# Expert results scattered with addition into two arrays of token sums, in place of one row for each token and choice

**Trace summary.** One profiled execution on the slowest core, in us unless ns is written; L12 is line 12 of the kernel. 1 busy time (PEld: TensorE's weight loads), 2 busy tenths in 40 slices (PEclk: granted clock), 3 DMA queues, 4 the chain that ended last, 5 costly groups with the idle time before them and its releaser, 6 DMA issues.

```text
span 452.8 us, 10414 instructions
## 1 busy us (share of the span) xinstructions
PE 364.6 (81%) x2750; PEld 268.1 (59%) x2751; DVE 264.7 (58%) x878; ACT 227.5 (50%) x580; POOL 237.0 (52%) x420
## 2 busy tenths in 40 slices
PE   1689889898898998979887669999989989998400
PEld 1567556565566665545665457787777877786200
DVE  3245865669976989752566424454445444453886
ACT  1222577776667766544641336565556655561100
POOL 1011225465357765877777416776767576864000
PEclk9998999999999999965978969999999999999655
DMA  8833410000012211222225744444454444501995
GB/s 248 322 133 136 137 59 22 25 21 20 20 33 87 73 61 48 87 82 77 78 104 179 247 124 138 149 149 139 128 162 150 137 146 155 160 23 39 329 358 201
DMA packets 35239, 56.44 MB, mean 125 GB/s; under 512 B 6969, under 2 KB 26240, under 8 KB 35200
## 3 DMA queue, kind: packets, MB, share of 16 engines
q1 hardware_dynamic: 28288, 38.13, 26.6%
q0 software_dynamic: 6912, 17.84, 10.9%
HBM read 32.36 MB, written 24.53 MB: 126 GB/s over the span
## 4 chain that ended last, share of the span: by engine, by line
PE 62%; DVE 14%; issue 8%; ACT 7%; DMA 4%; POOL 3%; SPq 1%; POOLq 0%; DVEq 0%; ACTq 0%
PE bank L1526 16%; PE bank L1542 8%; PE bank L1516 4%; PE bank L1253 4%; PE bank L1293 4%; PE bank L1424 4%; ACT scratch L1117 3%; PE bank L1278 3%; DMA w_f<-results_by_token 2%; PE bank L1387 2%; PE bank L1535 2%; PE bank L1301 2%; DVE mx L692 2%; DVE w_f L981 2%; ACT ot L1135 2%
## 5 line engine op out<-in xcount | busy, mean ns | idle before, releaser
L596 POOL DMA_INDIRECT results_by_token<-scratch,isel x80 | 78.5, 981 | 50.4 <-DVE scratch L973 28.3
L1167 ACT ACTIVATE qt<-bank,mod_cols 128x128 f32<-128x128 f32 x160 | 64.5, 454 | 53.6 <-PE bank L1516 52.9
L1526 PE MATMUL bank<-w_f,qt 128*128 x320 | 84.8, 388 | 1.3 <-ACT qt L1167 0.7
L567 POOL DMA_INDIRECT tokens_by_expert<-zrow,idx x64 | 63.5, 993 | 18.2 <-issue 16.6
L959 DVE TENSOR_TENSOR qt<-qt,bank 128x128 f32<-128x128 f32 x80 | 23.0, 288 | 79.0 <-ACT qt L1175 79.0
L1526 PEld LDWEIGHTS bank<-w_f,qt 128*128 128x128 f32 x320 | 55.5, 194 | 7.7 <-issue 2.5
L535 POOL TENSOR_TENSOR qk_s<-scratch 128x320 f32<-128x320 f32 x16 | 14.3, 897 | 64.4 <-DVE scratch L875 58.6
L1542 PE MATMUL bank<-w_f,qt 128*128 x160 | 47.9, 382 | 0.0
L692 DVE TENSOR_REDUCE mx<-bank 128x4 f32<-128x512 f32 x64 | 39.7, 683 | 9.7 <-PE bank L1253 9.3
L1516 PE MATMUL bank<-cf_s,xt 128*128 128x128 f32 x160 | 31.6, 281 | 11.7 <-issue 11.7
L973 DVE TENSOR_SCALAR scratch<-bank,wsel 128x256 f32<-128x256 f32 x80 | 38.0, 474 | 0.4 <-PE bank L1542 0.3
(11 more groups left out here) (194 smaller groups left out, 739.2 us busy)
## 6 DMA issues: line engine op xcount, KB each, us to landing
xt<-tokens_by_expert SPq DMA_DIRECT2D x80, 144.0 KB, 2.1
w_f<-results_by_token SPq DMA_DIRECT2D x16, 512.0 KB, 5.2
w_f<-in_wbig SPq DMA_DIRECT2D x16, 432.0 KB, 5.2
tokens_by_expert<-zpad SPq DMA_DIRECT2D x17, 144.0 KB
x_all<-in_x SPq DMA_DIRECT2D x16, 128.0 KB, 3.3
out<-x_all SPq DMA_DIRECT2D x16, 128.0 KB, 3.4
results_by_token<-scratch,isel POOLq DMA_INDIRECT x80
scratch<-in_wmod SPq DMA_DIRECT2D x2, 512.0 KB, 6.6
```

What stands on the lines that cost most here:

```text
L567: g.indirect_dma_start(out=z_dram, out_offset=bass.IndirectOffsetOnAxis(ap=idx[:, n, k:k + 1], axis=0), in_=zrow[:, n, :], in_offset=None) ...
L596: g.indirect_dma_start(out=y_dram, out_offset=bass.IndirectOffsetOnAxis(ap=isel[:, i:i + 1], axis=0), in_=fy[:, i % 4, :], in_offset=None, ...
L1167: a.activation(ht[:, i, k, :], banks[BK_FT + i][:, P * k:P * (k + 1)], ACT.Identity, bias=mod_cols[:, k:k + 1], scale=mod_cols[:, 2 + k:3 ...
L1526: last = mm(banks[BK_FG + i][:, 0:2 * F], ht[:, i, k, :], w_f[:, bass.ds(offs[0][t.d % UN] + (2 * GU + 2 * F * k), 2 * F)], start=(k == 0) ...
```

**Old kernel.**

| what | value |
|---|---|
| median of 3 runs (lowest, highest) | 455.38 us (451.94, 456.32) |
| profiled execution: own time, span | 454.61 us, 452.8 us |
| busy: TensorE, VectorE, ScalarE, GpSimd | 364.6, 264.7, 227.5, 237.0 us |
| mean granted TensorE clock | 0.925 |
| mean DMA rate over the span | 125 GB/s |

**Reference program.**

```python
topk_weight, topk_idx = _route(hidden, gate_weight, bias)        # 4 of 16 experts a token
topk_weight = topk_weight / (topk_weight.sum(-1, keepdims=True) + 1e-20)
weight_matrix = (one_hot(topk_idx) * (2.5 * topk_weight)[..., None]).sum(1)
g = jnp.einsum('th,nfh->ntf', hidden, gate_w)
u = jnp.einsum('th,nfh->ntf', hidden, up_w)
routed = jnp.einsum('ntf,nhf,tn->th', silu(g) * u, down_w, weight_matrix)
out = routed + _swiglu(hidden, sh_gate_w, sh_up_w, sh_down_w)
x = x + gb * out
```

**Patch.** Each token now has one row in each of two DRAM arrays of sums, one for the even tiles and one for the odd ones. The scatter of a tile adds its rows in memory to the array of its parity, and waits for the landing of the scatter two tiles before, which went to the same array; the first six scatters of all wait for the arrays to be cleared (a scatter at tile u runs in turn u + 4, and the wait begins with turn 6). SyncE clears both arrays with 32 stores of 128 KB during attention. The routed row holds one place (the token's number) for all experts in place of 16, so the row is 273 floats wide in place of 288, and VectorE no longer computes those places. The end loads two rows a token, two loads of 128 KB into eight rotating buffers, and adds them in one step before the step to the residual.

```diff
-ZW = D + 2 * NE
+ZW = D + NE + 1
+YS = 8
-    y_dram = nc.dram_tensor("results_by_token", (S * TOPK, D), F32, kind="Internal").ap()
+    y_sums = [nc.dram_tensor(f"sums_by_token{i}", (S, D), F32, kind="Internal").ap() for i in range(2)]
...
-        yc = w_f[:, 0:4 * TOPK * D].rearrange("p (s n) -> p s n", s=4)
+        yc = w_f[:, 0:YS * 2 * D].rearrange("p (s n) -> p s n", s=YS)
...
+                if j >= 2:
+                    if j == 2:
+                        sp.wait_ge(s_ones, ONES)
+                    for i in range(2):
+                        t = 2 * (j - 2) + i
+                        if t < 2 * NT:
+                            sp.dma_start(y_sums[t // NT][P * (t % NT):P * (t % NT + 1), :], zpad[:, 0:D]).then_inc(s_yz, 16)
...
-            for t in range(4):
-                sp.dma_start(yc[:, t, :], y_dram[TOPK * P * t:TOPK * P * (t + 1), :].rearrange("(p k) d -> p (k d)", k=TOPK)).then_inc(s_yl[t], 16)
+            def sums_load(t):
+                for i in range(2):
+                    sp.dma_start(yc[:, t % YS, D * i:D * (i + 1)], y_sums[i][P * t:P * (t + 1), :]).then_inc(s_yl[t % YS], 16)
+
+            for t in range(YS):
+                sums_load(t)
             for t in range(NT):
                 sp.wait_ge(s_c3, t + 1)
                 sp.dma_start(out[P * t:P * (t + 1), :], x_all[:, t, :]).then_inc(s_out, 16)
-                if t + 4 < NT:
-                    n = t + 4
-                    sp.dma_start(yc[:, t % 4, :], y_dram[TOPK * P * n:TOPK * P * (n + 1), :].rearrange("(p k) d -> p (k d)", k=TOPK)).then_inc(s_yl[t % 4], 16)
+                if t + YS < NT:
+                    sums_load(t + YS)
...
-                    g.tensor_copy(isel[:, i:i + 1], xt[:, i, bass.ds(e + (D + NE), 1)]).then_inc(s_fx, 1)
+                    g.tensor_copy(isel[:, i:i + 1], xt[:, i, D + NE:ZW]).then_inc(s_fx, 1)
...
-                    g.indirect_dma_start(out=y_dram, out_offset=bass.IndirectOffsetOnAxis(ap=isel[:, i:i + 1], axis=0),
-                                         in_=fy[:, i % 4, :], in_offset=None, bounds_check=S * TOPK - 1,
-                                         oob_is_err=False).then_inc(s_fys[i % 4], 16)
+                    if j >= 6:
+                        pool.wait_ge(s_fys[(i - 2) % 4], turn(u + (-2), 4, 16, 16))
+                    else:
+                        pool.wait_ge(s_yz, 16 * 2 * NT)
+                    g.indirect_dma_start(out=y_sums[i % 2], out_offset=bass.IndirectOffsetOnAxis(ap=isel[:, i:i + 1], axis=0),
+                                         in_=fy[:, i % 4, :], in_offset=None, bounds_check=S - 1, oob_is_err=False,
+                                         compute_op=ALU.add).then_inc(s_fys[i % 4], 16)
...
-                dve.wait_ge(s_msk, b + 1)
-                link(v.tensor_tensor_scan(place, cf_s[:, C_SEG:C_SEG + rb * NE], msk[:, n:n + rb, :].rearrange("p t e -> p (t e)"),
-                                          0.0, ALU.mult, ALU.add))
-                link(v.tensor_tensor(zrow[:, n:n + rb, D + NE:ZW], E3(place), bc(cf_s[:, C_TOK + n:C_TOK + n + rb], 2, NE), ALU.add))
...
-                v.tensor_tensor(y_[:, 0:2 * D], y_[:, 0:2 * D], y_[:, 2 * D:4 * D], ALU.add).then_inc(s_c1, 1)
+                v.tensor_tensor(y_[:, 0:D], y_[:, 0:D], y_[:, D:2 * D], ALU.add).then_inc(s_c1, 1)
                 dve.wait_ge(s_c1, t + 1)
-                v.tensor_tensor(y_[:, 0:D], y_[:, 0:D], y_[:, D:2 * D], ALU.add).then_inc(s_c2, 1)
-                dve.wait_ge(s_c2, t + 1)
                 v.tensor_tensor(x_all[:, t, :], x_all[:, t, :], y_[:, 0:D], ALU.add).then_inc(s_c3, 1)
```

More of the change, by code:

```diff
@@ L289, in build @@
         s_fys = [sem(f"tile_stored{i}") for i in range(4)]
-        s_yl = [sem(f"results_loaded{i}") for i in range(4)]
+        s_yz = sem("sums_cleared")
+        s_yl = [sem(f"results_loaded{i}") for i in range(YS)]
         s_c1 = sem("results_halved")
-        s_c2 = sem("results_summed")
         s_c3 = sem("tokens_done")
@@ L307, in build @@
         HW = RBM * NE
-        r_bufs = sb("r_bufs", [P, 7 * HW])
+        r_bufs = sb("r_bufs", [P, 6 * HW])
         gtmp = sb("gtmp", [P, RBM * 28])
@@ L327, in build @@
         isel = sb("isel", [P, UN], I32)
-        yc = w_f[:, 0:4 * TOPK * D].rearrange("p (s n) -> p s n", s=4)
+        yc = w_f[:, 0:YS * 2 * D].rearrange("p (s n) -> p s n", s=YS)
         MOD_STEPS, COPY_STEPS, WO_STEPS, COL_STEPS, SETUP_STEPS = 6, 9, 14, 19, 23
-        ONES = 12
+        ONES = 13
         block = ctx.enter_context(nc.Block())
@@ L630, in _ @@
             v.tensor_copy(cb_s[:], cb_stage).then_inc(s_ones, 1)
+            v.tensor_copy(zrow[:, :, D + NE], cf_s[:, C_TOK:C_TOK + NT]).then_inc(s_ones, 1)
             dve.wait_ge(s_su_act, 1)
@@ L698, in buffers @@
             def buffers(rb):
-                return (r_bufs[:, HW * i:HW * i + rb * NE] for i in range(7))
+                return (r_bufs[:, HW * i:HW * i + rb * NE] for i in range(6))
             def link(ins):
@@ L706, in route_scores @@
                 n, rb = BATCHES[b]
-                sc, ch, mk, rep, wgt, tmp, place = buffers(rb)
+                sc, ch, mk, rep, wgt, tmp = buffers(rb)
                 dve.wait_ge(s_rexp, n + rb)
@@ L978, in add_routed @@
             def add_routed(t):
-                y_ = yc[:, t % 4, :]
-                dve.wait_ge(s_yl[t % 4], 16 * (t // 4) + 16)
-                v.tensor_tensor(y_[:, 0:2 * D], y_[:, 0:2 * D], y_[:, 2 * D:4 * D], ALU.add).then_inc(s_c1, 1)
+                y_ = yc[:, t % YS, :]
+                dve.wait_ge(s_yl[t % YS], 32 * (t // YS) + 32)
+                v.tensor_tensor(y_[:, 0:D], y_[:, 0:D], y_[:, D:2 * D], ALU.add).then_inc(s_c1, 1)
                 dve.wait_ge(s_c1, t + 1)
-                v.tensor_tensor(y_[:, 0:D], y_[:, 0:D], y_[:, D:2 * D], ALU.add).then_inc(s_c2, 1)
-                dve.wait_ge(s_c2, t + 1)
                 v.tensor_tensor(x_all[:, t, :], x_all[:, t, :], y_[:, 0:D], ALU.add).then_inc(s_c3, 1)
@@ L1572, in _consts @@
     p = np.arange(P)
-    cf[:, C_TOK:C_TOK + NT] = (np.arange(NT)[None, :] * P + p[:, None]) * TOPK - 1
+    cf[:, C_TOK:C_TOK + NT] = np.arange(NT)[None, :] * P + p[:, None]
     cf[:, C_P], cf[:, C_PB], cf[:, C_ONE] = p, p * P, 1
```

**Forecast.** The prediction took TensorE to bound the loop and transfers the end, with VectorE the end's limit after the change. 455.4 - 10 (shorter end) + 0.7 (later last landing) gave about 446 us, 8 times in 10 between 440 and 471.

**Outcome.** The kernel now needs 7.1% more time.

The changed kernel takes 487.23 us against 455.04 us, a ratio of 1.071 (95% interval 1.066 to 1.076): 32 us slower. The profiled execution has a span of 484.6 us.

The account below looks back on a forecast made before the run.

Parts of the forecast that it names:

- What bounds the loop: Loop of tiles: bound by TensorE, busy 122.29 of 132 us, at 1.63 us a tile.
- The room for the addition: Scatters in the loop: two periods, 3.26 us, less 2.12 plain, leave 1.1 us; the addition needs 0.5 to 1 us.
- GpSimd's time: Scatters in the loop: 0.98 us of a plain scatter's 2.12 us are on GpSimd; the loop keeps its pace.
- the sentence on the other side: Loop: adding scatter takes 4.2 us, wait sets 2.1 us a tile, 24 us lost, about 470; slower by over 1%: 0.32.
- The forecast of about 10 us: End: 4.2 MB less to load is 11.7 us at 359 GB/s; VectorE becomes the limit, about 10 us kept.
- Routing and clearing at nothing: Before the loop: places dropped from routing and 32 clearing stores, spread over attention with idle DMA, change the time by nothing.

**Why the prediction was wrong.**

The prediction was 446 us, faster; measured were 487.23 us against 455.04. The main cause of the loss is the adding scatter, by two limits that lie close above each other in the loop of 80 tiles. Each scatter waits for the landing of the one two tiles before, and an adding scatter lands so late that this wait sets the pace at 2.32 us a tile; with four arrays, where the wait is not needed, the kernel took 464.23 us, 23 us less (it read only two of them at the end and so left out half of each sum). Below that wait, GpSimd needs 1.57 us for an adding scatter in place of 0.98, so that it can't go below 2.05 us a tile; with the addition taken out and the wait kept, so that the sums are lost, the kernel took 441.59 us, another 22.6 us less. Of the loop's 42.4 us, 183.63 to 161.20 is the wait (22.4 us) and 161.20 to 142.16 the longer work on GpSimd (19.0 us). The wait costs this only because the landing behind it is late: with the plain scatter the same wait held GpSimd up for 2.0 us in all.

- **What bounds the loop.** The prediction held TensorE to be its limit, at 1.63 us a tile. That was right for the kernel before. It overlooked how near the second limit lay: GpSimd's shortest distance of two scatters was 1.45 us, so 0.18 us more on each scatter was enough to make GpSimd the limit. The addition brought 0.59.
- **The room for the addition: the step that failed.** The prediction gave a scatter two periods, 3.26 us, took 2.12 us for a plain one and estimated 0.5 to 1 us for reading and adding, 2.6 to 3.1 us in all; no row stood behind that estimate. For a scatter at the end of the loop, with no tile load beside it, it fits: the last one of all landed after 2.69 us in place of 2.12, and nine of the last ten after 2.7. But in the loop an adding scatter lands after 3.8 to 3.9 us, and a plain one, with the addition out, after 2.5; the 2.12 us came from the last scatter of all and is not that of the loop. That the tile loads beside it make the difference is suggested by this, not tried by itself; two scatters that start 2.6 and 4.8 us after the last load was issued still took 3.7 and 3.9 us. And between the event that releases GpSimd and the start of the next scatter pass about 0.8 us, which the sum left out altogether. The timeline before showed them: VectorE's multiplication ended 0.78 us before the scatter that took its rows. So a plain scatter with 2.5 + 0.8 = 3.3 us already fills the two periods, and the 1.1 us of room was not there. With the measured terms, (3.9 + 0.8) / 2 = 2.35 us a tile, against 2.32 measured.
- **GpSimd's time.** The sum kept 0.98 us for a scatter. That a scatter might take more time on GpSimd stood only in the sentence on the other side, as one of two ways to a pace of 2.1 us and 470 us. The true pace was slower still, 2.32 us, because both happened and the wait came out above GpSimd's own pace of 2.05.
- **Why it takes GpSimd and the queue longer.** An adding scatter sends 144 packets where a plain one sends 48, because each row of 1 KB goes in a packet of its own and no longer four to a packet, and the packets of the 80 scatters take 78.0 us of all 16 DMA engines in place of 23.1. That GpSimd's longer time is spent on writing them is inferred from 1.57 against 0.98 us, and was not tried by itself. Waiting behind earlier scatters of tiles is not the reason: the first one, with none before it, took 1.63 us.
- **Why the wait can't simply go.** The Trainium skill, page "DMA: Bandwidth & Descriptors", section on rules for kernel authors, says that an accumulating transfer reads its destination and writes it later, and that another write in between is lost, so one waits for the earlier one's semaphore. No run here shows a lost addition, since none left two additions in flight on one array. Four arrays do without the wait on GpSimd, since VectorE already waits for the landing of four tiles before when it refills a buffer; but a kernel that keeps the whole sum would then have to load all four arrays at the end, and that was not measured.
- **The end.** The forecast of about 10 us came out: the end fell from 38.76 to 28.32 us, and with the addition taken out the change gained 12.2 us in all, 11.1 of them in the end. The reason was wrong, so that the size was in part luck. The prediction held transfers to be the limit before and VectorE after. Before, the chain of waits ran through VectorE's three additions for half of the end (49%) and through the loads for 24%. After, it runs through SyncE, which issues 32 loads of 128 KB, one every 0.47 us, with the first eight stores among them, where it issued 16 loads of 512 KB before; SyncE waited for VectorE 0.9 us in all, and VectorE's two additions take 0.42 us each. This is read from the chain; no run changed it.
- **Routing and clearing at nothing.** This held. The first scatter of a tile started at 272.65 us in place of 272.78, with 32 clearing stores and without the computation of the places. With the routed row at its old width it started at 269.8 us and with the addition taken out at 270.2, so runs differ here by up to 3 us.

**What to carry to other kernels.**

Before scatters are made to add in memory, price two things on them, not one: what the addition adds to the time of the engine that issues them, held against the smallest distance that this engine shows in the trace, and what the chain "start, landing, wake-up, next start" gives for each array. That chain, divided by the number of arrays, must stay under the pace of the loop, and the landing must be that of a scatter inside the loop, not of the last one. A gain at the end of a kernel is paid once; a term in a loop of 80 tiles is paid 80 times, so half a microsecond there outweighs 10 us at the end.

**What was not expected of the hardware.**

- An indirect scatter of up to 128 rows of 1 KB that adds in memory took GpSimd 1.57 us against 0.98 for the plain one, steady over 80 scatters (1.55 to 1.63 us), and landed after 3.8 to 3.9 us against 2.5 in the loop; behind the last tile loads it was mostly 2.7 against 2.1.
- It sent 144 packets, one for each row and 16 small ones, against 48 with four rows to a packet, and its packets took the DMA engines 3.4 times as long (78.0 against 23.1 us of all 16 over 80 scatters).
- Its transfers also slow others: the tile loads beside it landed in 2.5 us in place of 2.1.
- GpSimd started a plain scatter 0.78 us after the end of the multiplication that it waited for, and an adding one 0.84 us after the landing that it waited for.
